# A second attention ordered by batch, with value products that carry the sums of the softmax

**Trace summary.** How to read it: one execution, slowest core, us unless ns; L and a number is a source line. 1 busy time by engine, 2 the same in 40 slices (tenths; PEclk the granted TensorE clock), 3 DMA queues, 4 the chain that set the end, 5 groups by cost and what they waited for, 6 DMA issues and landing times. The chain is left out here.

```text
span 1557.7 us, 24646 instructions
## 1 busy us (share of the span) xinstructions
PE 1454.6 (93%) x7373; PEld 1212.8 (78%) x7374; DVE 1135.4 (73%) x1835; ACT 858.2 (55%) x2000; POOL 429.2 (28%) x408
## 2 busy tenths in 40 slices
PE   4779999999999999999999998999978999789998
PEld 3657887887888888888878887888766788578877
DVE  7587898889788887888987146685554888777733
ACT  5277477476676666674764342564324888233221
POOL 4323332333343143143333110000005555043300
PEclk8999999999999999999999999999999999989999
DMA  5411210310302212112112003110004442054201
GB/s 172 162 52 48 89 50 31 103 45 20 114 34 66 68 54 69 52 47 88 44 37 74 1 28 127 55 41 1 1 1 108 100 104 76 1 166 124 65 14 41
DMA packets 66138, 100.17 MB, mean 64 GB/s; under 512 B 8679, under 2 KB 33928, under 8 KB 65928
## 3 DMA queue, kind: packets, MB, share of 16 engines
q1 hardware_dynamic: 58300, 84.26, 17.3%
q0 software_dynamic: 2240, 7.34, 1.8%
q10 hardware_dynamic: 5548, 7.94, 1.4%
HBM read 84.62 MB, written 12.80 MB: 63 GB/s over the span
## 5 line engine op out<-in xcount | busy, mean ns | idle before, releaser
L199 DVE SCALAR_TENSOR_TENSOR ncode<-nsign,ncode 128x512 f32<-128x512 bf16 (+1 forms) x462 | 366.1, 793 | 61.2 <-ACT nsign L736 28.2
L736 ACT ACTIVATE nsign<-nnorm 128x512 bf16<-128x512 f32 x420 | 247.5, 626 | 51.6 <-DVE ncode L199 46.5
L668 POOL CAST qk_hi<-raw_qk 128x512 fp32r<-128x512 f32 x62 | 44.9, 724 | 369.3 <-PE pj L941 355.5
L744 ACT ACTIVATE prob<-prob,nmax 128x128 f32<-128x128 f32 x256 | 99.2, 389 | 50.2 <-DVE nmax L856 50.2
L939 PE MATMUL pj<-v_hi,cT_hi 128*128 128x512 f32 x264 | 104.3, 395 | 7.0 <-ACT V L701 7.0
L939 PE MATMUL pj<-cT_hi,qk_hi 128*128 128x512 f32 x256 | 105.9, 414 | 0.3 <-ACT V L701 0.2
L940 PE MATMUL pj<-v_lo,cT_hi 128*128 128x512 f32 x264 | 103.4, 392 | 0.0
L939 PE MATMUL pj<-xT_hi,qk_hi 128*128 128x512 f32 x256 | 101.3, 396 | 0.5 <-ACT V L701 0.5
L941 PE MATMUL pj<-cT_hi,qk_lo 128*128 128x512 f32 x256 | 101.8, 398 | 0.0
L940 PE MATMUL pj<-cT_lo,qk_hi 128*128 128x512 f32 x256 | 101.8, 397 | 0.0
L941 PE MATMUL pj<-v_hi,cT_lo 128*128 128x512 f32 x256 | 100.1, 391 | 0.0
(11 more groups left out here) (250 smaller groups left out, 3778.9 us busy)
## 6 DMA issues: line engine op xcount, KB each, us to landing
raw_qk<-in_wqk SPq DMA_DIRECT2D x31, 512.0 KB, 4.4
raw_o<-in_wo SPq DMA_DIRECT2D x32, 256.0 KB, 2.7
nraw<-in_nf_src POOLq DMA_DIRECT2D x28, 256.0 KB, 4.1
raw_v<-in_wv SPq DMA_DIRECT2D x28, 256.0 KB, 4.5
nf_dq<-nraw ACTq DMA_DIRECT2D x28, 256.0 KB, 2.8
raw<-nf_dq SPq DMA_DIRECT2D x22, 256.0 KB, 2.9
raw_first<-in_gq SPq DMA_DIRECT2D x18, 256.0 KB, 2.8
k1d_hi<-k_dram SPq DMA_DIRECT2D x32, 128.0 KB, 2.6
```

The costliest lines, as they stand in the source:

```text
L199: return dve.scalar_tensor_tensor(code, sign, float(NF4_CODE[k + 1]), code, op0=ALU.min, op1=ALU.max)
L668: pool.tensor_copy(dst, src).then_inc(s_whi, 1)
L736: act.activation(nsign[:, k % 4, :], nnorm[:, c % 2, :], ACT.Sign, bias=-nf4_threshold(lev)).then_inc(s_nsign, 1)
L744: e = act.activation(prob[:, h % 2, tile(b)], prob[:, h % 2, tile(b)], ACT.Exp, bias=nmax[:, h % 2, b:b + 1], accum_out=rsum[:, h % 2, b:b ...
```

**Timings so far.**

| what | before |
|---|---|
| median of 3 runs | 1557.62 us (1555.91 to 1559.38) |
| time of the profiled execution | 1559.65 us |
| span of the profiled execution | 1557.7 us |
| PE busy | 1454.6 us, 93% |
| DVE busy | 1135.4 us, 73% |
| ACT busy | 858.2 us, 55% |
| POOL busy | 429.2 us, 28% |

**Computes.**

```python
scale = HEAD_DIM ** (-0.5)                      # HEAD_DIM = 16
scores = jnp.einsum('bhqd,bhkd->bhqk', q, k) * scale
probs = jax.nn.softmax(scores, axis=-1)
out = jnp.einsum('bhqk,bhkd->bhqd', probs, v)
out = out.transpose(0, 2, 1, 3).reshape(b, sq, DIM)
return out @ Wo
...
x = x + jnp.tanh(g_xattn[1]) * _L1_xattn_ref(_layernorm(x, axis=-1), ctx_4096, ctx_4096, ...)
x = x + jnp.tanh(g_ffn[1]) * _L1_ffn_ref(_layernorm(x, axis=-1), ...)
```

**Change tried.** The units go by batch: eight key heads of a batch, then the next batch. A unit's scores are two products of 256 columns, each for two query heads, over 96 contracted rows in which high and low parts of queries and keys are stacked. To have them laid out so, the split queries are written to DRAM and read back for each batch, and the keys are read from DRAM with the batch's columns. The probabilities stay unnormalised: the transposed tile is the stationary operand of the value product, and a window of 128 columns of a tile of values and ones moves, so that the 16 results of a head stand beside their sum. A head's window also writes columns that the next heads overwrite. Four units share a bank, and VectorE divides 16 heads at a time. The copies of transposed probabilities alternate between ScalarE and VectorE. Transposing, projecting and adding a finished batch, and its statistics, are put at fixed steps of the next batch, and part of the layer norm, which now takes four batches at a time, at steps of later batches. The loop is unrolled.

```diff
--- before.py
+++ after.py
...
-            for part in range(2):
-                for twice in range(2):
-                    sp.dma_start(M.k1_dram[part, :, twice, :, :], M.k1_rows[part]).then_inc(s_ktwice, 16)
...
+    UNITS = NB * KV1
+    ROWS = 2 * 3 * DH1
+    VW = DH1 + 1
+    LAG_T, LAG_V = 3, 4
...
+        kd = sb("kd", [P, 2, KV1, 2, S], F32R, local)
+        qs = sb("qs", [P, 2, 2 * KV1, S], F32R, local)
+        prob = sb("prob1", [P, 4, HALF], F32, local)
+        probT = sb("probT1", [P, 2, HALF], F32, local)
+        attn = sb("attn1", [P, 2, D], F32, local)
+        aT_hi = sb("aT_hi", [P, KT, S], F32R, local)
+        aT_lo = sb("aT_lo", [P, KT, S], F32R, local)
+        xn = sb("xn1", [P, QUAD, D], F32, local)
+        vones = sb("vones", [P, NB * KV1 * VW + P - VW + 17], F32, local)
+        by_row = vones[:, 0:NB * KV1 * VW].rearrange("p (n e) -> p n e", e=VW)
...
+        extra = M.pj[3]
+        at_step = lambda c: NB * c + 13
+        out_steps = lambda c: (NB * c + 16, NB * c + 17)
+        acc_step = lambda c: NB * c + 18
+        ln_step = lambda t: NB * (t + 4) + 19
+        LN_EARLY = 3
+        STEPS = NB * (NB - 1) + 19
+        ln_bank = lambda t: extra if t < LN_EARLY else M.pj[t % 3]
+        wo_steps = [2 + k for k in range(KT)]
...
+            def load_keys(b):
+                for a in range(2):
+                    for part, src in enumerate((0, 1, 0)):
+                        sp.dma_start(kd[rows16(a, part), b % 2, :, a, :].bitcast(F32),
+                                     M.k1_rows[src].rearrange("j d t -> d j t")[:, :, tile(b)]).then_inc(s_in[b % 2], 16)
+
+            def load_queries(b):
+                for a in range(2):
+                    for part, src in enumerate((0, 0, 1)):
+                        sp.dma_start(qs[rows16(a, part), b % 2, :, :].bitcast(F32),
+                                     M.q_rows[src].rearrange("(u a d) t -> a d u t", a=2, d=DH1)[a][:, :, tile(b)]).then_inc(s_in[b % 2], 16)
+
+            def store_queries(j):
+                for t in range(KT):
+                    n = KT * j + t
+                    sp.wait_ge(s_qhi, n + 1)
+                    sp.dma_start(M.q_rows[0][t * P:(t + 1) * P, half(j)], q_hi[:, t, half(j)].bitcast(F32)).then_inc(s_qout[j], 16)
+                    sp.wait_ge(s_qlo, n + 1)
+                    sp.dma_start(M.q_rows[1][t * P:(t + 1) * P, half(j)], q_lo[:, t, half(j)].bitcast(F32)).then_inc(s_qout[j], 16)
+
+            for b in range(2):
+                sp.wait_ge(s_zero, b + 1)
+                load_keys(b)
+            store_queries(0)
+            sp.wait_ge(s_qout[0], 16 * 2 * KT)
+            load_queries(0)
+            load_queries(1)
             for k in range(KT):
                 sp.wait_ge(s_w_lo, k + 1)
+                sp.wait_ge(s_proj, 2 * KT)
                 sp.dma_start(M.w_raw[:, k, :], wo1[:, k, :]).then_inc(M.s_wraw[k], 16)
+            store_queries(1)
...
+            for b in range(2, NB):
+                if b == 4:
+                    sp.wait_ge(s_qout[1], 16 * 2 * KT)
+                    for u in range(3):
+                        load_gptq(sp, (M.raw_first, M.scale_first, M.zeros_first), M.s_first_in[u], gq, gs, M.zp, 0, u)
+                sp.wait_ge(s_score, NB * (b - 1))
+                load_keys(b)
+                load_queries(b)
...
+                m = n - LAG_T
+                if 0 <= m < UNITS and m % 2 == 0:
+                    act.wait_ge(s_pT, m + 1)
+                    if m >= 2:
+                        act.wait_ge(s_pv, m - 1)
+                    act.activation(probT[:, 0, :], M.tp[0][:, :], ACT.Copy).then_inc(s_pTc[0], 1)
+                for c in range(NB):
+                    if n == at_step(c) + 1:
+                        act.wait_ge(s_at, c + 1)
+                        if c:
+                            act.wait_ge(s_out, c)
+                        act.activation(aT_hi[:, :, :], by_k(extra), ACT.Copy).then_inc(s_ahi, 1)
+                for t in range(LN_EARLY):
+                    if n == ln_step(t) + 1:
+                        ln.high(act, t, ln_bank(t))
...
+            def normalize_half(q):
+                c, i = divmod(q, 2)
+                sums, heads = rec[:, i, :], by_head(M.sc[i])
+                dve.wait_ge(s_pv, QUAD * (q + 1))
+                if i == 0 and c >= 2:
+                    dve.wait_ge(s_at, c - 1)
+                dve.reciprocal(sums, heads[:, :, DH1]).then_inc(s_rec, 1)
+                dve.wait_ge(s_rec, q + 1)
+                dve.tensor_tensor(attn[:, c % 2, i * 256:(i + 1) * 256].rearrange("p (h d) -> p h d", d=DH1),
+                                  heads[:, :, 0:DH1], sums.unsqueeze(2).broadcast_to([P, QUAD * REP1, DH1]),
+                                  ALU.mult).then_inc(s_norm, 1)
+
+            for n in range(STEPS + 1):
+                if n < UNITS:
+                    dve.wait_ge(s_score, n + 1)
+                    scores = M.pj[n % 3][:, :].rearrange("p (a k) -> p a k", a=REP1)
+                    if n >= 4:
+                        dve.wait_ge(s_exp, n - 3)
+                    dve.tensor_reduce(nmax[:, n % 4, :], scores, AX.X, ALU.max, negate=True).then_inc(s_nmax, 1)
+                m = n - LAG_T
+                if 0 <= m < UNITS and m % 2 == 1:
+                    dve.wait_ge(s_pT, m + 1)
+                    if m >= 2:
+                        dve.wait_ge(s_pv, m - 1)
+                    dve.tensor_copy(probT[:, 1, :], M.tp[1][:, :]).then_inc(s_pTc[1], 1)
+                m = n - LAG_V
+                if m >= QUAD and m % QUAD == 0 and m // QUAD <= 2 * NB:
+                    normalize_half(m // QUAD - 1)
+                if n in wo_steps:
                     split_w(wo_steps.index(n), KT + wo_steps.index(n) + 1)
+                for c in range(NB):
+                    if n == at_step(c) + 1:
+                        dve.wait_ge(s_ahi, c + 1)
+                        dve.tensor_tensor(aT_lo[:, :, :], by_k(extra), aT_hi[:, :, :], ALU.subtract).then_inc(s_alo, 1)
+                    if n == acc_step(c):
+                        dve.wait_ge(s_out, c + 1)
+                        dve.scalar_tensor_tensor(M.acc[:, c, :], extra[:, :], M.tg[:, 1:2], M.acc[:, c, :],
+                                                 op0=ALU.mult, op1=ALU.add).then_inc(s_acc, 1)
+                        dve.wait_ge(s_acc, c + 1)
+                        ln.take_stats(dve, c)
...
+            ln.variance(dve, 1)
+            ln.low(dve, LN_EARLY, ln_bank(LN_EARLY))
+            ln.newton(dve, 1)
+            for t in range(QUAD, NB):
+                ln.normalize(dve, t)
+            for t in range(QUAD, NB):
+                ln.low(dve, t, ln_bank(t))
...
+            def output(c, parts):
+                if 0 in parts:
+                    pe.wait_ge(s_alo, c + 1)
+                    if c == 0:
+                        pe.wait_ge(s_w_lo, 2 * KT)
+                for k in parts:
+                    pe.matmul(extra[:, :], aT_hi[:, k, :], w_hi[:, k, :], start=(k == 0), stop=False)
+                    pe.matmul(extra[:, :], aT_hi[:, k, :], w_lo[:, k, :], start=False, stop=False)
+                    mm = pe.matmul(extra[:, :], aT_lo[:, k, :], w_hi[:, k, :], start=False, stop=(k == KT - 1))
+                if KT - 1 in parts:
+                    mm.then_inc(s_out, 1)
+
+            for n in range(STEPS + 1):
                 if n < UNITS:
+                    b, j = divmod(n, KV1)
+                    if j == 0:
+                        pe.wait_ge(s_in[b % 2], 192 * (b // 2 + 1))
+                    if n < 3:
+                        pe.wait_ge(s_qlo, 2 * KT)
+                    else:
+                        pe.wait_ge(s_exp, n - 2)
+                    for i in range(2):
+                        mm = pe.matmul(M.pj[n % 3][:, 256 * i:256 * (i + 1)], qs[0:ROWS, b % 2, 2 * j + i, :],
+                                       kd[0:ROWS, b % 2, j, :, :].rearrange("p a k -> p (a k)"), start=True, stop=True)
+                    mm.then_inc(s_score, 1)
+                m = n - LAG_T
+                if 0 <= m < UNITS:
+                    pe.wait_ge(s_exp, m + 1)
+                    if m >= 2:
+                        pe.wait_ge(s_pTc[m % 2], m // 2)
                     for a in range(REP1):
                         mm = pe.transpose(M.tp[m % 2][:, tile(a)], prob[:, m % 4, tile(a)], M.ident[:, :])
                     mm.then_inc(s_pT, 1)
+                m = n - LAG_V
+                if 0 <= m < UNITS:
+                    q = m // QUAD
+                    if m == 0:
+                        pe.wait_ge(s_vin, 1)
+                    if m % QUAD == 0 and q >= 2:
+                        pe.wait_ge(s_norm, q - 1)
+                    pe.wait_ge(s_pTc[m % 2], m // 2 + 1)
                     for a in range(REP1):
+                        col = ((m % QUAD) * REP1 + a) * VW
+                        mm = pe.matmul(M.sc[q % 2][:, col:col + P], probT[:, m % 2, tile(a)], vones[:, m * VW:m * VW + P],
 ```

(219 more changed lines are left out.)

57 lines of the change are left out of this document (9 added, 48 removed).

**After the run.** Change in run time: -1.1%.

The changed kernel takes 1540.26 us (median of 4 runs, 1537.29 to 1544.0) against 1558.05 us for the kernel before, measured beside it (4 runs), a ratio of 0.9888 with a 95% interval of 0.9862 to 0.9914. The profiled execution took 1538.91 us, its span is 1537.1 us. TensorE is busy for 1433.8 us of it, VectorE for 1101.4, ScalarE for 840.1 and GpSimd for 351.9.

A forecast was written before the change was run, and what follows sets the result against it. TensorE was taken to bound the second attention: 8 us more in the loop, 3 for round trip and stalls, 20 less behind it, sum -9, taken as -14 for high bounds and earlier stalls. Forecast 1543.5 us, range 1531 to 1556.

The forecast's parts named there:

- The unit: Second attention's loop: one unit takes 1.60 us instead of a mean 1.95, 64 units 102 us instead of about 125.
- The batch work: Four transposes and twelve 512-column products per batch, added to the second attention's loop: 3.7 us each, 30 for eight.
- the three early norm transposes: Layer norm transposes moved into the second attention's loop: 1.3 us more TensorE work.
- The tail: Behind the second attention's loop, last batch's projection, last tiles' norm and hand-over: about 17 us against 37.
- The round trip of the queries and stalls: Second attention's loop: 3 us added for queries going through DRAM and stalls at fixed steps.
- the prices of a product and of the scores: Second attention's loop: at most 0.28 us per 512-column projection product and 0.35 us for a unit's scores, both called high.
- The strongest way to a slower time: Second attention's loop: unit stays at 1.95 us, batch work adds 31; -20 becomes +14, kernel 1572 us; slower had 0.09.

**Why the prediction was right.**

The main cause is that a unit costs TensorE less. A unit is one key head of one batch: its score products, transposes and value products. Over 64 units the mean fell from 1.95 to 1.57 us, which is about 24 us of an engine that sets the pace of the loop. This is shown from three sides. With the scores' products made twice, the unit grew from 1.57 to 1.80 us and the kernel took 12.4 us more (1552.67 against 1540.26). With nothing but 128 stationary columns in every value product, the kernel before took 1545.9 us instead of 1557.47. And with the spreading undone but the cheap unit kept, the kernel took 1536.59 us, no slower than the change. So the two parts of the cheaper unit are worth about 12 us each, and their sum of 24 is more than the measured 17.8, since the rest of the change gives some back.

1. The unit was forecast at 1.60 us and measured 1.57, so the forecast of 23 us less for 64 units was nearly exact (32 units of 2.11 and 32 of 1.80 against 64 of 1.57 are 24.6). The reason for the slow half of the units was not named: in the kernel before, 32 units used 64 stationary columns and took 2.11 us instead of 1.80. The trace has a gap of 0.17 us ahead of the weight loads at each change of width, two in each of these units. With 128 columns everywhere these gaps are gone. The Trainium skill says in "TensorEngine Tiling (Array Packing)", section Key Properties, that changing the tiling mode drains TensorE. The gaps of 0.17 us would fit that if 64 columns are such a mode, which no run here shows.
2. The batch work, which transposes and projects a finished batch, was priced at no more than 3.7 us for a batch, 30 for eight. In the loop a batch adds 3.2 us: 1.47 us for each half of its products less the overlap, and 0.43 for its transposes. That is 22.5 us for the seven batches that run in the loop, and 23.8 with the three early norm transposes, where 31.3 were forecast; the eighth batch is in the tail. This term was over-sized by the eighth batch, which the tail's estimate held too, and by taking 0.28 us for a product that takes 0.23 to 0.25.
3. The tail was forecast at 17 us instead of 37 and measured 18.6. It was the right size and yet not a gain: what left the tail entered the loop at TensorE's full price. The forecast's own terms, 31 us into the loop and 20 out of the tail, said so too. With all batch work behind the loop the loop takes 110.6 us and the tail 42.0, with it spread 136.2 and 18.6, so that the sums differ by only 2 us, the lower one without spreading. In the plain units of this loop TensorE has no idle time into which the work could go.
4. The round trip of the queries and stalls were priced at 3 us. The loop grew by 5.3 us; with 24.6 less for the units and 23.8 more for the batch work, about 6 are left for stalls. Its start took 6.5 us more than before (14.3 instead of 7.8 us) for nearly the same work. The wait for the queries, 3.2 us, lies ahead of this start. Within it ScalarE, whose program has the split of the output weights ahead of the copy that TensorE needed, stood 3.3 us behind the load of these weights, and TensorE stood 4.2 us behind ScalarE, at a mean granted clock of 0.52. With the split moved six steps later the same units took 8.2 us; the kernel took 1535.26 us, 5.0 less, which agrees, though the two sets of runs overlap. A second stall came with the root of the norm that moved into the loop: two table loads of 1.28 us on ScalarE, and 1.7 us of waiting on TensorE. This term was under-sized by half.
5. The second attention's stretch as a whole fell by 12.5 us, and the forecast put 14. The terms summed to 9, and 5 were added because the prices of a product and of the scores were high bounds and the loop before had stalls too; measured, the terms are 24.6 us less for the units, 23.8 more for the batch work, about 6.1 more for stalls, 18.4 less in the tail and 0.6 more in the query projection. That the total came so near is in part luck, since the over-sized batch work paid for the under-sized stalls. The kernel's 17.8 us hold 5 more, which the forecast did not have. One source is seen: the change also removed four copies of the keys from DRAM to DRAM, which had stood ahead of the first attention's loads, and with them put back the bias landed after 11.4 us instead of 5.0. In the total this left 1.6 us (1541.82 against 1540.26), within the scatter. The scatter is another: the second attention began 6.6 us earlier than in the kernel before, but with wide value products alone, in a kernel that is the same up to there, it began 2.8 us earlier too. How the 5 us divide between these two stays open.
6. The strongest way to a slower time, that the fixed order keeps the unit at 1.95 us, did not come true: the plain units run at 1.57 us from one to the next, and with each score product made twice the extra products appear in the period in full.

**What to carry to other kernels.**

Before work is moved from behind a loop into it, see which engine sets the loop's pace: work for that engine is only moved, and here 23 us of tail became 26 us of loop. The gain lies in making that engine's step shorter, and small irregular shapes are worth a look: units with value products of half the width took 0.32 us more here, not less, and the extra time stood at the changes between the widths. A load whose result is needed late belongs at a late step of an engine's program: put at the first free step, it held up the copy behind it, and the loop's start took 6 us more than with the late step. And an operation that needs a table of its own brings two table loads where it stands between exponentials; here TensorE waited 1.7 us behind them.

**What the runs showed of the hardware that was not expected.**

In the kernel before, stationary tiles of 64 columns between tiles of 128 cost 0.17 us at each change of width, seen as idle time ahead of the weight load, although eight narrow loads themselves took 0.85 us against 0.97. At the loop's start the mean granted clock was 0.52 of full speed for 14.3 us, near the lower of its two levels (1.2 of 2.4 GHz), after TensorE had waited 3.2 us for the queries; four transposes that take 0.60 us at full clock took 1.05 there. ScalarE took 1.28 us to load a table, once on the way from the exponential to the square root and once on the way back. Where four copies of the keys from DRAM to DRAM stood ahead of it in the queue, a load of 256 KB took 11.4 us to land instead of 5.0.
